# Cross attention rotated by elements with masked key slabs, stage borders, and a mask by quadrants

**Profiler page.** How to read it: one execution, slowest core, us unless ns; L and a number is a source line. 1 busy time by engine, 2 the same in 40 slices (tenths; PEclk the granted TensorE clock), 3 DMA queues, 4 the chain that set the end, 5 groups by cost and what they waited for, 6 DMA issues and landing times.

```text
span 964.2 us, 31104 instructions
## 1 busy us (share of the span) xinstructions
PE 910.6 (94%) x11688; PEld 787.7 (82%) x11688; DVE 829.8 (86%) x1636; ACT 701.1 (73%) x1581; POOL 591.2 (61%) x568
## 2 busy tenths in 40 slices
PE   5999999999879999999999899789999999999998
PEld 4888888988657888888888799667788888887998
DVE  4678887887679999999999688689999999998786
ACT  2666666666558888888887666588888888886664
POOL 3444445444367777777778244567777777775563
PEclk9999999999979999999999999899999999999999
DMA  7200100000000000000000000000000000000011
GB/s 205 76 3 3 37 7 3 4 3 4 2 1 2 2 1 2 1 3 1 2 2 2 13 2 1 24 1 2 1 2 1 2 2 2 2 2 2 12 35 46
DMA packets 17740, 12.50 MB, mean 13 GB/s; under 512 B 4876, under 2 KB 16056, under 8 KB 17592
## 3 DMA queue, kind: packets, MB, share of 16 engines
q1 hardware_dynamic: 17592, 10.50, 3.9%
HBM read 8.40 MB, written 2.10 MB: 11 GB/s over the span
## 4 chain that ended last, share of the span: by engine, by line
PE 39%; POOL 23%; DVE 20%; issue 14%; ACT 2%; DVEq 1%; DMA 0%; SPq 0%; POOLq 0%; ACTq 0%
POOL rn L1460 23%; DVE ss L1173 7%; PE ps L467 6%; PE ps L416 6%; PE ps L706 4%; PE ps L362 4%; DVE qT L1215 4%; PE ps L690 2%; PE ps L692 2%; PE ps L691 2%; PE ps L367 2%; PE ps L372 2%; DVE y_all L1242 1%; DVE rot L1197 1%; DVE ssc L1181 1%
## 5 line engine op out<-in xcount | busy, mean ns | idle before, releaser
L1460 POOL TENSOR_TENSOR rn<-ssc,nhalf 128x16 f32<-128x16 f32 x64 | 242.0, 3781 | 33.3 <-DVE ssc L1181 33.1
L1451 POOL TENSOR_TENSOR t<-raw,tab 128x512 f32<-128x512 f32 x128 | 163.3, 1299 | 101.0 <-DVE rot L1197 92.1
L749 ACT ACTIVATE probX<-ps 128x1024 f32<-128x1024 f32 x64 | 67.1, 1049 | 72.4 <-PE ps L372 72.2
L847 ACT ACTIVATE raw<-ps 128x1024 f32<-128x1024 f32 x64 | 65.5, 1023 | 57.8 <-PE ps L510 57.7
L1394 POOL TENSOR_TENSOR kT<-kraw,tabx 128x512 f32<-128x512 f32 x32 | 40.6, 1268 | 97.4 <-ACT kraw L758 97.4
L508 PE MATMUL ps<-wr,hr 128*128 128x512 f32 x192 | 87.4, 455 | 1.6 <-ACT hTl L822 1.0
L1041 DVE TENSOR_REDUCE top<-ps 128x8 f32<-128x1024 f32 x64 | 78.0, 1219 | 11.6 <-PE ps L362 9.5
L569 PEld LDWEIGHTS ps<-kT 64*128 64x128 f32 x1024 | 63.7, 191 | 28.0 <-issue 28.0
L598 PEld LDWEIGHTS ps<-vl,probX 128*64 128x64 f32 x2048 | 64.9, 137 | 23.4 <-issue 21.2
L553 PE MATMUL ps<-ident,rot 128*128 128x128 f32 x512 | 68.4, 278 | 16.5 <-DVE rot L1197 8.6
L553 PEld LDWEIGHTS ps<-ident,rot 128*128 128x128 f32 x512 | 60.4, 143 | 27.4 <-DVE rot L1197 14.8
(11 more groups left out here) (143 smaller groups left out, 2670.8 us busy)
## 6 DMA issues: line engine op xcount, KB each, us to landing
out_dram<-x_all SPq DMA_DIRECT2D x8, 256.0 KB, 2.5
wqkv<-L_ffn_wqkv_dram SPq DMA_DIRECT2D x2, 768.0 KB, 7.1
w<-L_ffn_w_dram SPq DMA_DIRECT2D x2, 341.0 KB
x_all<-x_dram SPq DMA_DIRECT2D x1, 512.0 KB, 5.7
y_all<-ctx_dram SPq DMA_DIRECT2D x1, 512.0 KB, 7.1
wol<-L_ffn_wo_dram SPq DMA_DIRECT2D x2, 256.0 KB, 4.5
x_all<-x_dram SPq DMA_DIRECT2D x1, 256.0 KB, 3.3
y_all<-ctx_dram SPq DMA_DIRECT2D x1, 256.0 KB, 3.7
```

What stands on the lines that cost most here:

```text
L1451: eng.tensor_tensor(w[:, :, :, dst], r[:, :, :, src], bc(tab[:, 1:4:2, dst].unsqueeze(2), [128, 2, HL, H2]), ALU.mult)\
L1460: eng.tensor_tensor(rn[:, b, :], ssc[:, b, :], nhalf[:, :], ALU.pow).then_inc(l_rn.sem, 1)
```

**Starting point.**

| | before |
|---|---|
| median of 3 runs | 971.04 us (970.26 to 972.23) |
| profiled execution | 966.08 us |
| its span | 964.2 us |
| TensorE matmul (PE) busy | 910.6 us, 94% |
| TensorE weight load (PEld) busy | 787.7 us, 82% |
| VectorE (DVE) busy | 829.8 us, 86% |
| ScalarE (ACT) busy | 701.1 us, 73% |
| GpSimd (POOL) busy | 591.2 us, 61% |

**Reference program.**

```python
# cross attention, 16 heads of 8 features, queries from x, keys and values from ctx
q = rope(proj(layernorm(x), Wq, bq)); k = rope(proj(ctx, Wk, bk)); v = proj(ctx, Wv, bv)
x = x + proj(softmax(q @ k.T * 8 ** -0.5) @ v, Wo, bo)
# rope(z) = z * cos + rotate_half(z) * sin, rotate_half = concat([-z2, z1])
y = layernorm(x)
for l in range(2):
    h = shift_token(y)                      # half of the features come from the token before
    q, k, v = split(h @ wqkv[l])            # 8 heads of 64 features
    q, k = l2norm(q) * q_scale, l2norm(k) * k_scale
    q, k = rotary_xpos(q, k)
    y = y + local_attention(q, k, v) @ wo[l]    # masked where i < j or i > j + 64
    h = layernorm(shift_token(y)) * ln_g + ln_b
    a, g = split(h @ w1[l] + b1[l])
    y = y + (a * gelu(g)) @ w2[l] + b2[l]
out = x + y
```

**Change tried.** In the cross attention, queries and keys are each projected into two blocks of 128 rows, the plain one and one with the halves of each head swapped. A row tile of 32 rows now holds four heads of 8 rows. VectorE makes the rotated queries with two products and a sum; GpSimd makes the rotated keys with one product, one sum, and a product by a 0/1 mask that spreads them over four slabs, of which each is zero outside one head per row tile. The scores multiply the one query block by each masked slab. The order of steps on TensorE and VectorE changes. The mask of the layers goes in by four products of 64 rows and 64 columns rather than two of 128 and 128. At the borders of the stages, the second layer starts one clock earlier, two one-element activations are put behind the last exponent and the last Gelu of a stage, some PSUM banks and waits are others, and part of the first rotation of layer 1 is issued a clock later.

```diff
-        at = F_AT[-1] + NP + 1
+        at = F_AT[-1] + NP
...
-        qT = sb("qT", [128, QKB, SLABS, 128])
+        qT = sb("qT", [128, QKB, 128])
         kT = sb("kT", [128, QKB, SLABS, 128])
-        prob = qT[:, :, :, :].rearrange("p (b q) n t -> p b (q n) t", b=2)
+        prob = sb("prob", [128, 2, HL, 128])
...
-        kraw = sb("kraw", [128, 2, SLABS, 128])
+        kraw = sb("kraw", [128, 2, 2, 128])
+        krot = sb("krot", [128, 128])
+        qcos = sb("qcos", [128, 128])
...
         def ht_bank(g):
-            return LB_QK if g < 2 else LB_HT
+            return BIN if g < 3 else LB_HT
+
+        def down_bank(p):
+            return FB_UP[3] if p == NP - 1 else FB_DOWN
...
-                    for n in range(SLABS):
-                        mm = eng.matmul(ps[:, bank, n * 128:(n + 1) * 128], wqx[:, i, n, :], hT[:, s % HTB, i, :],
+                    for a in range(2):
+                        mm = eng.matmul(ps[:, bank, a * 128:(a + 1) * 128], wqx[:, i, a, :], hT[:, s % HTB, i, :],
                                         start=True, stop=True)
                     mm.then_inc(done.sem, 1)
...
                     project(1, BK, x_kp, x_kr)
+                if active(X_OUT):
+                    project_out()
+                if active(X_QK):
+                    project(0, BQ, x_qp, x_q)
                 if active(X_TOP):
                     maxima_T()
                 if active(X_ST):
                     project_v()
-                if active(X_OUT):
-                    project_out()
                 if active(X_S) or active(X_ST):
                     scores(1)
-                if active(X_QK):
-                    project(0, BQ, x_qp, x_q)
+                if active(X_PV):
+                    weigh()
                 if active(X_IN):
                     tokens_T()
-                if active(X_PV):
-                    weigh()
...
-                    if layer == 0 and s == 0:
-                        eng.wait_ge(x_q.sem, after(x_q, NS - 1))
-                    if layer == 0 and s == 2:
+                    if g < 3:
+                        clock = L_AT[0] + t
+                        eng.wait_ge(x_v.sem, after(x_v, min(clock - X_ST, NS - 1)))
+                        eng.wait_ge(x_topc.sem, after(x_topc, min(clock - X_TOP, NS - 1)))
...
-                            eng.wait_ge(l_htc.sem, after(l_htc, 1))
...
-                    if s == 0:
-                        if layer == 0:
-                            eng.wait_ge(x_exp.sem, after(x_exp, NS - 1))
-                        else:
-                            eng.wait_ge(y_in.sem, after(y_in, g + NS - 1))
+                    if s == 0 and layer == 0:
+                        eng.wait_ge(x_exp.sem, after(x_exp, NS - 1))
+                    if s == 0 and layer > 0:
+                        eng.wait_ge(y_in.sem, after(y_in, layer * NS + NS - 3))
...
-                        eng.matmul(ps[:, LB_S + c, :], identb[:, :], bandm[:, :], start=True, stop=True)
+                        r = slice(DL * c, DL * (c + 1))
+                        for half in range(2):
+                            eng.matmul(ps[64 * half:64 * (half + 1), LB_S + c, :], identb[r, r], bandm[r, half, :],
+                                       start=True, stop=True)
...
-                    for n in range(SLABS):
-                        eng.activation(kraw[:, s % 2, n, :], ps[:, BK, n * 128:(n + 1) * 128], ACT.Identity,
-                                       bias=kbias[:, n:n + 1]).then_inc(x_kr.sem, 1)
+                    for a in range(2):
+                        eng.activation(kraw[:, s % 2, a, :], ps[:, BK, a * 128:(a + 1) * 128], ACT.Identity,
+                                       bias=kbias[:, a:a + 1]).then_inc(x_kr.sem, 1)
...
+                if t - L_SCORE == NS - 1:
+                    eng.activation(spare[:, :], onecol[:, :], ACT.Gelu)
...
+                if t - F_UP == NP - 1 and layer < LAYERS - 1:
+                    eng.activation(spare[:, :], onecol[:, :], ACT.Exp)
...
+                for dst, src in ((wqx[:, 0, :, :], wx[:, 0, :]), (wqx[:, 1, :, :], wx[:, 1, :]), (perm[:, :, :], ident[:, :])):
+                    heads = src.rearrange("p (n j d) -> p j n d", j=TILES, d=DX)
+                    plain = dst[:, 0, :].rearrange("p (j n d) -> p j n d", n=SLABS, d=DX)
+                    swapped = dst[:, 1, :].rearrange("p (j n d) -> p j n d", n=SLABS, d=DX)
+                    eng.tensor_copy(plain, heads).then_inc(setup_w, 1)
+                    eng.tensor_copy(swapped[:, :, :, 0:HALFX], heads[:, :, :, HALFX:DX]).then_inc(setup_w, 1)
+                    eng.tensor_copy(swapped[:, :, :, HALFX:DX], heads[:, :, :, 0:HALFX]).then_inc(setup_w, 1)
...
-                    eng.wait_ge(x_st.sem, after(x_st, s - QKB))
                     if s == 0:
                         eng.wait_ge(mid_in, 16 * N_MID)
-                    eng.tensor_tensor(qT[:, s % QKB, :, :], ps[:, BQ, :].rearrange("p (n t) -> p n t", t=128),
-                                      bc(tabx[:, 0:1, :], [128, SLABS, 128]), ALU.mult).then_inc(x_q.sem, 1)
+                    eng.wait_ge(x_q.sem, after(x_q, s - 1))
+                    eng.tensor_tensor(qcos[:, :], ps[:, BQ, 0:128], tabx[:, 0, :], ALU.mult).then_inc(x_q.sem, 1)
+                    eng.tensor_tensor(ps[:, BQ, 128:256], ps[:, BQ, 128:256], tabx[:, 1, :], ALU.mult).then_inc(x_q.sem, 1)
+                    eng.wait_ge(x_q.sem, after(x_q, s, 2))
+                    eng.wait_ge(x_st.sem, after(x_st, s - QKB))
+                    eng.tensor_tensor(qT[:, s % QKB, :], ps[:, BQ, 128:256], qcos[:, :], ALU.add).then_inc(x_q.sem, 1)
...
                     stats2(1)
+                if active(X_QK):
+                    rotate_q()
                 if active(X_S):
...
-                if active(X_QK):
-                    rotate_q()
+                if t == L_AT[0] + L_ROT + 1:
+                    first_rotation()
                 if active(X_PV):
...
+            def first_rotation():
+                step_l(0, L_ROT, True)
...
+                if delayed:
+                    cosines()
+                    add_sines()
+                    split_tokens()
+                    unit_norm(0)
+                    return
+                if layer > 0 and t == L_ROT + 1:
                     unit_norm(0)
                 if active(L_ROT):
                     squares()
                     clamp()
+                if layer == 0 and t == L_ROT:
+                    return
+                if active(L_ROT):
                     cosines()
...
-                    eng.tensor_tensor(kT[:, s % QKB, :, :], kraw[:, s % 2, :, :],
-                                      bc(tabx[:, 1:2, :], [128, SLABS, 128]), ALU.mult).then_inc(x_k.sem, 1)
+                    both = kraw[:, s % 2, :, :]
+                    eng.tensor_tensor(both, both, tabx[:, :, :], ALU.mult).then_inc(x_k.sem, 1)
+                    eng.wait_ge(x_k.sem, after(x_k, s, 1))
+                    eng.tensor_tensor(krot[:, :], kraw[:, s % 2, 0, :], kraw[:, s % 2, 1, :], ALU.add).then_inc(x_k.sem, 1)
+                    eng.wait_ge(x_k.sem, after(x_k, s, 2))
+                    eng.wait_ge(x_st.sem, after(x_st, s - QKB))
+                    eng.tensor_tensor(kT[:, s % QKB, :, :], bc(krot[:, :].unsqueeze(1), [128, SLABS, 128]),
+                                      bc(selin[:, SLABS:2 * SLABS].unsqueeze(2), [128, SLABS, 128]), ALU.mult)\
+                       .then_inc(x_k.sem, 1)
```

More of the change, by code:

```diff
@@ L51, in build @@
     ROWS = 32
-    COMBOS = 8
     SLABS = 4
     TILES = 4
-    FREQS = DX // 2
+    HALFX = DX // 2
     PADV = 160
-    Q_FROM = [(0, slice(0, 4)), (1, slice(4, 8))]
-    K_FROM = [(0, slice(0, 8, 7)), (1, slice(1, 3)), (0, slice(3, 5)), (1, slice(5, 7))]
     X_STAT, X_IN, X_QK, X_S, X_TOP, X_ST, X_PV, X_OUT, X_Y = range(9)
@@ L102, in build @@
         shiftm = sb("shiftm", [128, 128])
-        bandm = sb("bandm", [128, CH * 128], bf16)
+        bandm = sb("bandm", [128, 2, CH * 128], bf16)
         ropel = sb("ropel", [128, 4, DL])
@@ L107, in build @@
         tabx = sb("tabx", [128, 2, 128])
-        selin = sb("selin", [128, SLABS])
+        selin = sb("selin", [128, 2 * SLABS])
         onesb = sb("onesb", [128, 128], bf16)
-        bias4 = sb("bias4", [SLABS, ROWS])
-        biasx = sb("biasx", [SLABS, 128])
-        kbias = sb("kbias", [128, SLABS])
+        bkcol = sb("bkcol", [128, 1])
+        kbias = sb("kbias", [128, 2])
+        perm = sb("perm", [128, 2, 128])
         bqcol = sb("bqcol", [128, 1])
@@ L119, in build @@
         wx = sb("wx", [128, 4, D])
-        wqx = sb("wqx", [128, 2, SLABS, 128])
+        wqx = sb("wqx", [128, 2, 2, 128])
         box = sb("box", [128, D])
@@ L149, in build @@
         ssc = sb("ssc", [128, 2, 2 * HL])
+        spare = sb("spare", [128, 1])
         rn = sb("rn", [128, 2, 2 * HL])
@@ L200, in build @@
         x_stat, x_mv, x_ve, x_rstd, x_norm = (signal(n) for n in ("x_stat", "x_mv", "x_ve", "x_rstd", "x_norm"))
```

(63 more changed lines are left out.)

**Effect.** Change in run time: -3.8%.

The changed kernel takes 932.58 us (median of 4 runs, 932.46 to 932.83), the kernel before 970.65 us (4 runs, 965.47 to 972.23). The ratio is 0.9617, 95% interval 0.9581 to 0.9653: 38 us or 3.8% faster. The execution whose trace is shown was 932.66 us long, that of before 966.08 us, so the two traces show 33.4 us of the 38 (spans 964.2 and 930.7 us). The rest is the spread of the kernel before, whose profiled execution was a short one.

A forecast was written before the change was run, and what follows sets the result against it. The prediction took TensorE to bound the cross attention, with loops over VectorE and GpSimd close behind, and VectorE to be nearly full in the layers. Sum: 971 - 31 - 2 - 5 = 933 us, 8 in 10 between 922 and 947.

The forecast's parts named there:

- TensorE sets the pace of the cross attention: Cross attention: TensorE is busy all 40 us between 200 and 240 us, VectorE 31.4 and GpSimd 19.6.
- 6.3 us a clock: Cross attention: expected clock after the change, against 7.26 us before and 6.17 us from TensorE's saving alone.
- 1.09 us: Cross attention: TensorE's loss per clock from halving the key and query projections, 1.09 us apiece; 35 us over 32 clocks.
- three loops over the engines: Cross attention: TensorE 6.17 us a clock, VectorE 5.9, and scores through exponent, copy and rotation to next scores about 5.9.
- Its three operations: Cross attention, GpSimd: the 1267 ns key multiplication becomes 1267 plus half and a quarter of that, about 2.3 us.
- The three on VectorE: Cross attention, VectorE: one 690 ns rotation becomes three operations of a quarter of the columns, 0.85 us together.
- way to the other side: Cross attention: GpSimd's steps over 4 us, key loop past 7.5 us a clock, stage grows 8 us; chance of slower 0.03.
- 31 us for the stage: Cross attention: saving expected at 6.3 us a clock, out of 35 us from TensorE's products alone.
- 2 us for the mask: Self-attention layers: saving from the quadrant mask on TensorE, worth at most 1.7% with VectorE busy 98.29 of 100 us.
- 5 us for the borders: Stage borders: saving from one schedule clock less before layer two, early activation tables and the later first rotation.

**Why the prediction was right, and where its steps were not.**

**The main cause.** The prediction said that TensorE sets the pace of the cross attention and that half of the products for queries and keys go away. That is the cause of the measured gain. With the projections of the changed kernel issued twice and nothing else touched, its steady clock went from 6.32 to 7.21 us (7.26 before the change) and the kernel from 932.6 to 953.1 us. Of the 25.1 us that the change gained in the 27 clocks behind the fill of the pipeline, 20.8 were gone.

**But only together with the new order of steps.** The prediction gave the order no part in the gain. With the products halved and the steps in their old order the kernel took 948.4 us and the clock was 6.65 us or more: a loop over the weighing, VectorE's reciprocal and first maxima, the second scores, the queries and the transposes took over. With only the transposes ahead of the weighing it took 944.6 us, since TensorE waited for ScalarE to empty the PSUM bank that they write. With the old number of products and the new order the clock was 7.21 us. So by clocks the order alone is worth 0.05 us (7.26 to 7.21, ScalarE's fewer copies included), the products alone 0.6 at most, and both 0.94: in the steady clock the order was worth almost nothing while TensorE had more to do, and 0.33 us or more, 12 to 16 us of the kernel, once it had less. The 27 clocks behind the fill say the same: 201.8 us before, 197.5 with the new order alone, 190.0 with the halved products alone, 176.7 with both. (The new order alone has the new steps of VectorE, ScalarE and GpSimd too.)

**6.3 us a clock was right for a wrong reason.** The prediction subtracted 1.09 us from 7.26, got 6.17, and added 0.13 for three loops over the engines said to be close to binding. None of them binds in the changed kernel: the chain stays on TensorE, and GpSimd idles up to 1.3 us a clock waiting for the copied keys. (A loop over VectorE does bind, at 6.65 us, when the halved products stand in the old order.) The 1.09 us subtracted were the right total, though the eight instructions are only 0.89 of them, and the 0.13 us added stand where 0.15 us of another cause belong. The sum on TensorE's own list is: 0.89 us less for eight instructions, measured by putting them back; 0.2 us less because the queries' products no longer follow products in row tiles (their group took 1.09 us before and 0.45 after, and of those 0.64 us only 0.45 are the four instructions taken away); 0.15 us more because the first transpose now follows the weighing in column tiles (0.26 against 0.11 us). That is 7.26 - 0.94 = 6.32. The Trainium skill, "TensorEngine Tiling (Array Packing)", section Key Properties, says that a change of the tiling mode drains TensorE; the extra 0.19 and 0.15 us at the two changes of tile shape agree with that, though the page gives no figure and no run here isolates such a drain.

**The sizes of the new operations** came out right, on GpSimd by luck. Its three operations, forecast at 2.3 us, took 2.28. But the forecast took 1267 ns plus half and a quarter of that (1.27, 0.63 and 0.32 us, which is 2.22), and measured were 1.04 us for the product by the mask, 0.78 for the product by the table and 0.45 for the sum. The three on VectorE, estimated at 0.85, took 0.84. The prediction's way to the other side, over 4 us on GpSimd, did not occur; its 978 us also left out the 7 us that the forecast gave mask and borders, with which that sum ends at 972.

**31 us for the stage was too much.** The traces show 22.7. The mis-sized term is the number of clocks: the prediction took 0.96 us for all 32, but the first four clocks, in which the pipeline fills and TensorE has gaps (27.5 us busy of the first 40 before the change), became slower, from 24.6 to 27.0 us. The 27 clocks behind them gave 25.1 us. In the fill the traces show TensorE at half pace until about 35 us in the changed kernel (eight projections 2.08 us), until about 15 us in the one before (1.16 us at 18 us). From 17 to 36 us the chain of waits lies on TensorE for 93% of the time, so the slower pace accounts for the slower fill. Why TensorE's pace rose later is open: it did so in the trace of every variant of the changed kernel, at 31 to 36 us, also with the 16 projections put back, and of the kernel before there is one trace.

**2 us for the mask was too little.** The prediction allowed TensorE's saving at most the 1.7% that VectorE was idle, which holds, and then took 2 us of it. Before the change the steady clocks of each layer began at 8.18 us and slowed to 8.27; in the changed kernel they stay at 8.18. With the whole mask put back into the changed kernel the 8.27 returned, and the kernel took 936.8 us, 4.2 more; by the traces the layers gained 3.7 us by the whole change and lost 3.6 with that mask. So TensorE's list held the later clocks at 8.27 us. That the 8.18 us are VectorE's own time is not shown: it is busy 98.31 of 100 us, and the chain goes over it and GpSimd.

**5 us for the borders was too little.** With all of them taken back the kernel took 940.7 us, 8.1 more. With the delay of the first rotation alone taken back it took 937.4, 4.8 more: 2.4 us of rotation stood ahead of a residual sum on VectorE, for which the last weighing waited 3.4 us, and TensorE was granted half its clock for 17.1 us rather than 6.8. The border to the second layer, with one clock of the schedule less, was worth 3.4 us by the traces.

**The sum.** Predicted were 38 us, measured by medians 38.1, but the traces show 33.4. The forecast had about 8 us too much for the cross attention and 4 too little for mask and borders, and 4.6 us more come from the profiled execution of the kernel before, which was that much shorter than its median. Where that kernel loses those 4.6 us in its longer executions stays open, since none of them was profiled. So the direction and the engine that binds were understood, and that the time came within a microsecond of the forecast is luck.

**What to carry to other kernels.**

When work is taken from the engine that binds, its in-order list also loses what covered the waits of the others: look at which steps stood between a copy out of a PSUM bank and the next write to it, and between a product and the reduction that it releases, and move long steps that wait for nothing new (here the weighing) into those gaps. Test the removal and the reordering apart and together; here neither alone showed what the pair is worth. At a border between two stages, put the last short step of the old stage ahead of the long first step of the new one on a shared engine.

**What the hardware showed that was not expected.**

- Full-size products directly behind products in row tiles took 0.64 us for four instructions against 0.45 us elsewhere, and the first transpose behind products in column tiles 0.26 us against 0.11: which steps are neighbours on TensorE was worth 0.15 to 0.2 us at these two changes of shape.
- On GpSimd a product of 128x512 with both inputs repeated along an axis took 1041 ns, while the product of before with one repeated input took 1267 ns for the same size; a 128x256 product in place took 782 ns, more than half of either.
- Four bf16 mask products of 64 rows and 64 columns took 0.41 us together against 0.59 us for two of 128 and 128, 512 elements streamed through each, so they ran side by side, but not at half the time.
- Having less to do at the start did not make the start faster: eight projections took 2.08 us until about 35 us and 1.16 us after it, while in the kernel before they took 1.16 us from 18 us on. A granted clock of 1.00 in the first stretches of a profile did not show this; the durations of equal instructions did.
